# Idle matmuls in the gaps of TensorE's order, and all loads on one queue

### Which function is being tuned?

```python
x = _layernorm(x + _L0_attn_ref(x, ...))        # one head of 128, rope, no output projection
x = _layernorm(x + _L0_xattn_ref(x, ctx, ctx, mask, ...))   # 16 heads of 8, keys masked
x = _layernorm(x + _L0_ffn_ref(x, ...))         # one-head attention, then a soft mixture:
    gates = softmax(x @ Wg + bg)                # 8 experts, hidden 512
    hmid = relu(einsum('bsh,ehd->bsed', x, W1) + b1)
    eout = einsum('bsed,edh->bseh', hmid, W2) + b2
    return x + einsum('bse,bseh->bsh', gates, eout)
x = _layernorm(x + _L1_attn_ref(x, ...))        # 16 heads of 8
x = _layernorm(x + _L1_xattn_ref(x, ctx, ...))  # 16 heads, gelu, two inner layernorms
x = _layernorm(x + _L1_ffn_ref(x, ...))         # router, 8 experts of hidden 256, weights of the top two:
    h = silu(x @ w_gate[e].T) * (x @ w_up[e].T)
    out = out + dense_w[:, e:e+1] * (h @ w_down[e].T)
```

### Which lines change?

Three things. A stream `f` of idle matmuls is added to TensorE's order, 122 of them, each a product of zeros with 256 columns into a part of a PSUM bank that no step uses just then (`UNUSED` is kept by the steps; the many lines that only set it are left out below). They wait for nothing. Ahead of the merged order stand `WARM` = 14 more with 512 columns. The order of all other steps stays as it was. VectorE zeroes `idle` as its first instruction, and TensorE waits for that once. And SyncE issues all loads, without the wait for the head; the first projection's weights come second, the mask after the context.

```diff
+WARM = 14
 TENSOR = (
-    "000c1d00cd10c0d0101ww010000101110www1010110w01w10wwwg10011000010100010001100h0100010010011000011110110000111110110110111"
-    "11111011000101010010110101100111001111101g0000001001h10110101110111010110101")
+    "0fffffffffff00c1df0fff0cd10cf0d010ff1wffffw01ff000fffff01ff011f1f0www1010110w01w10wwwg10011000010100010001100h0100010010"
+    "01100001111011000011111011011011111111011000fff1ff010ff1ffffff0fff0f101101fff01ffff1f00ffff1fff1ffffff10fff0ffff1ffffff1"
+    "1f1ffffffffffffffffffffffff1ffff01ffffffg00fff00001001h10110101110111010110101")
+UNUSED = [None] * TILES
...
             sp.dma_start(head[:, 0:H_FIRST], t["head"][:, 0:H_FIRST]).then_inc(head_in, 16)
+            at = slice(W_PARTS[0], W_PARTS[1])
+            sp.dma_start(watt[:, at], t["watt"][:, at]).then_inc(watt_in[0], 16)
             sp.dma_start(head[:, H_FIRST:N_HEAD], t["head"][:, H_FIRST:N_HEAD]).then_inc(head2_in, 16)
-            sp.wait_ge(head_in, 16)
             sp.dma_start(cs[:].rearrange("p t d -> p (t d)"), t["ctx"]).then_inc(ctx_in, 16)
+            sp.dma_start(kmask8[:], t["mask"]).then_inc(mask_in, 16)
...
+            def idling():
+
+                while True:
+                    i = 0 if UNUSED[0] else 1
+                    mm(at_bank(UNUSED[i], i, TWO, TWO), idle[:, 0:P], idle[:, 0:TWO], start=True, stop=True)
+                    yield
...
-            merge(pe, {"0": tile(0), "1": tile(1), "c": context(0), "d": context(1), "g": gating(0), "h": gating(1), "w": shared()}, TENSOR)
+            pe.wait_ge(idle_filled, 1)
+            for _ in range(WARM):
+                mm(at_bank("b", 0, 0, BANK), idle[:, 0:P], idle[:], start=True, stop=True)
+            merge(pe, {"0": tile(0), "1": tile(1), "c": context(0), "d": context(1), "g": gating(0), "h": gating(1), "w": shared(), "f": idling()}, TENSOR)
...
-            at = slice(W_PARTS[0], W_PARTS[1])
-            act.dma_start(watt[:, at], t["watt"][:, at]).then_inc(watt_in[0], 16)
             nc.scalar.preload_act_table_set("natural_log_exp_and_others")
-            act.dma_start(kmask8[:], t["mask"]).then_inc(mask_in, 16)
...
+            v.memset(idle[:], 0.0).then_inc(idle_filled, 1)
+
             dve.wait_ge(watt_in[0], 16)
```

More of the change, by code:

```diff
@@ L139, in merge @@
     for name in streams:
-        assert next(streams[name], "ended") == "ended", name
+        assert name == "f" or next(streams[name], "ended") == "ended", name
 def y_home(f, e):
@@ L298, in build @@
         wmix32_in = [sem(f"wmix32_in{n}") for n in loads]
-        filled, rotated, masked, rows_done = sem("filled"), sem("rotated"), sem("masked"), sem("rows_done")
+        filled, rotated, masked, idle_filled = sem("filled"), sem("rotated"), sem("masked"), sem("idle_filled")
         hi_by_pool = Signal(sem("wmix_hi_by_pool"), parts0)
@@ L423, in single @@
                     transpose(at_bank("x", i), xs[:, i]).then_inc(*pe_did[i].done("x2T"))
+                    UNUSED[i] = "a"
                     yield
@@ L435, in single @@
                 last.then_inc(*pe_did[i].done(f"v{a}"))
+                UNUSED[i] = "b" if a and i else None
                 yield
@@ L443, in single @@
                 last.then_inc(*pe_did[i].done(f"s{a}"))
+                UNUSED[i] = "c"
                 yield
@@ L454, in single @@
                 last.then_inc(*pe_did[i].done(f"o{a}"))
+                UNUSED[i] = "x"
                 yield
@@ L483, in mha @@
                     mm(at_bank("c", i), xT[:, i], weight("m2q"), start=True, stop=True).then_inc(*pe_did[i].done("m2.qt"))
+                UNUSED[i] = "b" if m else "c"
                 yield
@@ L499, in mha @@
                         open_scores(g)
+                    UNUSED[i] = None
                     yield
@@ L637, in mixture @@
                         last.then_inc(*pe_did[i].done(f"1.down{n}"))
+                    if (kind, n) == ("down", (PAIRS0, E)[f] - 1):
+                        UNUSED[i] = "a"
                     yield
```

### What did one profiled run look like?

The page is one execution under the profiler, slowest core; times in us unless marked ns, Lnnn a source line. Parts: engine busy times, 40 slices in busy tenths (PEclk is TensorE's granted clock), DMA queues, the critical chain, the costliest instruction groups (busy, mean ns, idle before and its releaser), DMA issues.

```text
span 130.7 us, 3291 instructions; the slowest of 8 cores (126.5 to 130.7 us)
## 1 busy us (share of the span) xinstructions
PE 111.2 (85%) x1214; PEld 90.1 (69%) x1214; DVE 85.8 (66%) x285; ACT 56.7 (43%) x161; POOL 52.8 (40%) x89
## 2 busy tenths in 40 slices
PE   0689998789999999999999976887892699999950
PEld 0457764644777889999979844755471499999940
DVE  0386478556336766372869559838747599999992
ACT  3022113440225678977476455155490532534210
POOL 8101999993000597999555500001011157000011
PEclk9999999975799999999999999996555557999998
DMA  3699999999200000000000000000000000000001
GB/s 114 165 347 308 294 314 351 325 338 341 123 5 0 3 5 3 5 0 0 5 0 0 5 0 3 5 0 3 0 5 0 0 0 0 0 5 3 5 0 40
DMA packets 2480, 10.19 MB, mean 78 GB/s; under 512 B 408, under 2 KB 1056, under 8 KB 1568
## 3 DMA queue, kind: packets, MB, share of 16 engines
q1 hardware_dynamic: 2176, 9.68, 23.0%
q10 hardware_dynamic: 288, 0.30, 0.8%
HBM read 9.84 MB, written 0.13 MB: 76 GB/s over the span
## 4 chain that ended last, share of the span: by engine, by line
PE 73%; DVE 16%; issue 3%; DMA 3%; ACT 2%; POOL 1%; POOLq 0%; DVEq 0%
PE bank L399 9%; PE bank L402 7%; PE bank L621 6%; PE bank L404 6%; PE bank L403 6%; PE bank L527 6%; PE bank L635 5%; PE bank L407 5%; PE bank L668 4%; PE bank L511 3%; DVE probs L941 3%; DMA head<-in_head 3%; PE bank L416 3%; PE bank L410 2%; PE bank L434 2%
## 5 line engine op out<-in xcount | busy, mean ns | idle before, releaser
L404 PE MATMUL bank<-x,wmix 128*128 128x128 f16 x128 | 25.0, 228 | 0.0
L403 PE MATMUL bank<-x,wmix 128*128 128x128 f16 x128 | 25.0, 228 | 0.0
L402 PE MATMUL bank<-x,wmix 128*128 128x128 f16 x128 | 25.0, 228 | 0.0
L1165 POOL TENSOR_TENSOR wmix<-wmix 128x512 f16<-128x512 f32 (+1 forms) x24 | 23.8, 995 | 0.9
L1183 POOL TENSOR_TENSOR rstd<-ve,half 128x1 f32<-128x1 f32 x8 | 4.7, 583 | 46.5 <-DVE ve L855 46.5
L1179 POOL TENSOR_TENSOR h<-h 128x256 f16<-128x256 f32 x16 | 10.6, 670 | 18.8 <-ACT h L779 18.8
L402 PEld LDWEIGHTS bank<-x,wmix 128*128 128x128 f16 x128 | 13.5, 105 | 0.4
L403 PEld LDWEIGHTS bank<-x,wmix 128*128 128x128 f16 x128 | 13.1, 102 | 0.3
L404 PEld LDWEIGHTS bank<-x,wmix 128*128 128x128 f16 x128 | 13.2, 103 | 0.0
L997 DVE SCALAR_TENSOR_TENSOR ys<-bank,gates,ys 128x128 f32<-128x128 f32 x30 | 9.8, 345 | 3.1 <-PE bank L621 2.7
L770 ACT ACTIVATE h<-bank 128x256 f32<-128x256 f32 x16 | 6.1, 384 | 11.2 <-PE bank L404 11.2
(11 more groups left out here) (189 smaller groups left out, 256.2 us busy)
## 6 DMA issues: line engine op xcount, KB each, us to landing
wmix<-in_wmix SPq DMA_DIRECT2D x7, 1024.0 KB, 15.7
watt<-in_watt SPq DMA_DIRECT2D x1, 900.0 KB, 18.9
watt<-in_watt SPq DMA_DIRECT2D x1, 584.0 KB, 5.1
watt<-in_watt ACTq DMA_DIRECT2D x1, 256.0 KB, 3.6
watt<-in_watt SPq DMA_DIRECT2D x1, 256.0 KB, 2.9
head<-in_head SPq DMA_DIRECT2D x1, 192.0 KB, 3.4
cs<-in_ctx SPq DMA_DIRECT2D x1, 128.0 KB, 2.2
out<-head SPq DMA_DIRECT2D x2, 64.0 KB, 1.6
```

Of the source, the lines that this page charges most:

```text
L402: mm(out, left(0), right(0), start=first, stop=False, skip_group_check=check)
L403: mm(out, left(0), right(1), start=False, stop=False, skip_group_check=check)
L404: return mm(out, left(1), right(0), start=False, stop=last, skip_group_check=check)
L1165: g.tensor_tensor(wmix[:, 1, at], wmix32[:, at], wmix[:, 0, at], ALU.subtract).then_inc(*lo_by_pool.done(n))
```

### What were the times without the change?

| | |
|---|---|
| median of 2 runs | 132.69 us (132.66 to 132.72) |
| profiled execution, its own time | 132.5 us |
| its span (slowest core, core 5) | 130.7 us; the eight cores 126.5 to 130.7 us |
| TensorE busy | 111.2 us (85%), 1214 matmuls |
| VectorE busy | 85.8 us (66%) |
| ScalarE busy | 56.7 us (43%) |
| GpSimd busy | 52.8 us (40%) |
| loads | 10.19 MB, in the first 34 us |
| mean granted TensorE clock | 0.886 to 0.919 of full over the cores |

### Faster or slower?

Change in run time: -5.3%.

| | before | after |
|---|---|---|
| median | 133.79 us (10 runs) | 126.09 us (11 runs, 125.73 to 126.27) |
| ratio to the kernel before | | 0.9466, 95% interval 0.9438 to 0.9494 |
| span of the slowest core, profiled | 130.7 us | 124.3 us (core 0) |
| spans of the eight cores | 126.5 to 130.7 us | 123.1 to 124.3 us |
| mean granted clock over the cores | 0.886 to 0.919 | 0.990 to 1.000 |

What follows compares the result with a forecast made beforehand. Bound by a chain through all engines in the attention parts, with TensorE's clock down, and by throughput in the mixtures. L647 at 97.7 plus 26.84 gives 124.5 us of span, so 126.5 us; range 124.8 to 130.5.

Steps and rivals of the forecast that it cites:

- Price of an idle matmul: TensorE, 256 columns: 112 ns at full clock, 214 at half; by the skill's figure each at least 25 ns dearer.
- Start: Up to the first projection: idle matmuls delay L429 to 8.2 us, 3.2 later than core 5 before; bounds 6.0 and 9.8.
- From L429 to L511 at full clock: First projection to scores: 9.1 us instead of core 7's 10.04, so L511 at 17.3 us against 18.85.
- No fall at 27 us: L511 to fourth L668 block: core 1's 15.83 us plus 0.2 for 17 idle matmuls; first half gains 4.8 us.
- First mixture: Fourth L668 block to m2.xT of tile 0: 40.79 us as before, untouched by any edit, ending at 74.1 us.
- Second stretch: m2.xT to router matmul L647: net -1.3 us on 24.93, bounds -2.2 and +0.9, so L647 at 97.7 us.
- 0.9 us for fillers outside gaps: Second attention stretch: 8 idle matmuls stand where TensorE did not wait, costing 8 x 0.112 = 0.9 us.
- 2.2 us for shorter groups: Second attention stretch: matmul groups on the path shrink at full clock, -2.2 us after ScalarE's table reload.
- Second mixture, no gain: L647 to the end: 26.84 us as before, since VectorE holds the pace; bounds 0 and -2.7.
- Loads, nothing on the path: Loads at the start: one queue without wait neither costs nor gains on the path; idle matmuls cover them to 6.7 us.
- case without cover: Start: without idle matmuls over the loads, each microsecond of a later head is one of the end.
- Rivals: Some core falls once, 129.2 us (0.17); first fall stays, 129.9 (0.07); clock falls in second stretch as now, 136.3 (0.10).

Runs made afterwards that it cites:

- warm8_start3: The changed kernel with 8 matmuls ahead of the order instead of 14, and 3 behind the first transpose instead of 11: 123.69 us, ratio 0.927.
- trimmed8: The changed kernel without 8 idle matmuls in the second stretch for which TensorE did not wait: 126.05 us, ratio 0.944.
- loads_only: The kernel before with only the new loads (one queue, order of need, no wait), no idle matmuls: 133.64 us, ratio 1.000.
- short_start_old_loads: `warm8_start3` with the loads of the kernel before: 128.56 us over six runs, 125.38 us once, the others 127.85 to 129.48; too far apart for a ratio.
- idle_only: The changed kernel with the loads of the kernel before, all idle matmuls kept: 126.03 us, ratio 0.949.

### Why was the prediction right, point by point?

- **Price of an idle matmul**: 112 ns at full, 428 ns for 512 columns at half, taken from 128-column rows. Measured: 11 from 7.17 to 8.37 us, 109 ns each, and 14 in 6.04 us. Right. The Trainium skill (TensorE: Matmul & The Clock Gate, section Back-to-back issue gap) has 81 ns for 128 columns with the weight load in a stream, and 131 ns for 512. The trace does not agree on 128 columns (56 ns); 109 ns for 256 lies between the two figures. The forecast took the first figure alone for its "at least 25 ns dearer", which does not follow from the two.
- **Start**: L442 at 8.2 us forecast, 8.37 on core 0. The way to it was a little off: core 7's 4.9 us to the rise was too short for core 0, where all 14 ran at half, and too long for core 6 (4.48 us for the 14). The bounds held all eight, 6.81 to 8.37 us. What the prediction did not see is that most of this delay bought nothing: `warm8_start3` starts 3.2 us sooner and ends 2.5 us sooner.
- **From L429 to L511 at full clock**: 9.1 us forecast, 17.46 - 8.37 = 9.09 measured.
- **No fall at 27 us**: 16.0 us forecast from L511 to the fourth L668 block, 16.46 measured. The 0.4 us more lies ahead of the second L530, which waits for VectorE's row1v by then (L507 idle for 0.56 us, 0.29 on core 1 before). It is not the 17 fillers: with the same 17, `warm8_start3` needs 15.8 to 16.2 us over the eight cores (16.02 on core 2, forecast 16.0), the changed kernel 16.4 to 16.8. VectorE's own instructions from `head` (L891) to row1v took 1.67 us on core 0 of the changed kernel and 1.10 on core 2 of `warm8_start3`. Why they were longer is open.
- **First mixture**: 40.79 forecast, 40.92 measured.
- **Second stretch**: -1.3 us forecast, -2.03 measured. The 0.9 us for fillers outside gaps was mis-sized: `trimmed8` puts all 8 at 0.1 us, since what they delay was given back at the next scores. With that, the 2.2 us for shorter groups fit; they were not measured by themselves.
- **Second mixture, no gain**: 26.84 forecast, 26.56 measured. The prediction had named less than 26.8 us here as a sign of being wrong, and it came, on all eight cores: 26.55 to 26.64 us against 26.81 to 26.89 before. The step that half clock costs nothing there was off by a quarter of a microsecond. It rested on cores 1 and 5 of before, which differ in how long they were at half, but both of which began the mixture at half. Part of the gain is the router matmul itself, 0.39 us for 0.60; how the rest comes about is not shown.
- **Loads, nothing on the path**: right in the change (`loads_only` 1.000). The price named for the case without cover, one microsecond for each of delay, was too low: `short_start_old_loads` lost 1.7 us in its best run and 4.2 to 5.8 in the others, since several loads were waited for and the clock went with them.
- **Rivals**: none of those with a fall came. All eight cores of the profiled execution are at full clock from 70 to 119 us. The slowest core now differs from the fastest by 1.2 us, which the forecast had put within 1.5.

The two largest misses (0.4 too short in the first part, 0.7 too long in the second stretch) went against each other, so the span of 124.3 is nearer to the 124.5 forecast than its terms are. That closeness is in part luck; the mechanism, clock held up in both stretches and loads off the path, is what the runs show.

### What carries over to other kernels?

Where TensorE's granted clock sinks in stretches of short, waiting matmuls, matmuls of zeros put into the gaps of its fixed order held it at full here, and cost next to nothing as long as they ended before the wait did (24 of them in a gap of 2.89 us). Ahead of the first data keep only as many as fit before the data lands: each further one is a delay of the whole chain. Then look at the loads again, since a wait that was covered is now open, and here an open wait cost the clock besides its own length.

### What did the runs show of the hardware that was not expected?

- Matmuls with operands of zeros count for the clock: mean granted clock 0.990 to 1.000 against 0.886 to 0.919, and 0.989 to 1.000 in `idle_only`, where nothing else was changed.
- In `warm8_start3` eight matmuls of 512 columns and 3 of 256 ran from 1.2 us on, and every core had full clock in or right behind the first projection at 5.2 to 5.6 us. On core 5 before, TensorE worked without a break from 9.7 to 20 us, on fp32 and a few bf16 matmuls, and was still at half in its scores at 18.85 us; the other seven cores, on the same work, were at full in theirs (0.69 us, at 15.2 to 19.0 us).
- The column of the granted clock shows 1.00 from the first microsecond, also in 1.19 to 7 us of the changed kernel, where 14 matmuls of 512 columns took 431 ns each, near the forecast's 428 for half clock. Before the first change in a trace only durations tell the level.
